# No end of phase between trees and padded attention; the padded attention's first work goes ahead of the trees' last turning

## What was changed

Both phases get a shared object, `PaddedHead`. It has the semaphores `q_full`, `q_in`, `s_full`, `b_full` and `b_in`, which were the padded phase's own, and helpers for the query product, the turning of the value bias, its product, the scores and their evictions.

- Between the two phases `end_phase()` is gone: the trees' semaphores are neither cleared nor given back there.
- In the trees' Block, PE does `project(0)`, the turning of the bias, `scores(0)` and the bias product after `norm_T(2)` and before `norm_T(3)`; ACT does `queries(0)` and the bias columns between the same two.
- `norm_T(3)` uses banks 2 and 3 in the place of 4 and 5, which now hold the scores of block 0.
- In the padded Block, PE begins with `project(1)` and ACT with `queries(1)`. DVE scales both sets of rows, masks block 0 and only then adds the bias product.
- New waits stand at the start of the padded Block on the trees' last semaphores: SP's load on `n_full`, PE's `project(1)` on `xT_in`, DVE's first mask and ACT's first weight split on `pads`.
- The two `nc.Block()` statements stay as they are.

```diff
                             norm_T(blk - 1)
+                    head.queries(act, 0)
+                    head.bias_columns(act)
                     norm_T(NB - 1)
@@ (TensorE, trees)
-                            transpose_pair(pe, 4 + u, xs4[:, 2 * u:2 * u + 2, :]).then_inc(n_full, 1)
+                            transpose_pair(pe, (4 if blk < NB - 1 else 2) + u, xs4[:, 2 * u:2 * u + 2, :]).then_inc(n_full, 1)
@@
                         if blk:
                             norm_T(blk - 1)
+                    head.project(pe, 0)
+                    pe.wait_ge(o_in, 2 * NB)
+                    head.turn_bias(pe)
+                    pe.wait_ge(xT_in, 2 * NB - 2)
+                    pe.wait_ge(keym, 1 + NB)
+                    head.scores(pe, 0)
+                    head.bias_product(pe)
                     norm_T(NB - 1)
@@ (SyncE, padded)
+                    sp.wait_ge(head.trees_n_full, 2 * NB)
                     sync_tail(sp)
@@ (ScalarE, padded)
                         if j == 0:
+                            act.wait_ge(head.pads, 1)
                             act.wait_ge(ld_w[LAST_LOAD[0]], 32 * LAST_LOAD[1])
...
-                    act.wait_ge(b_full, 1)
-                    act.activation(bv_cols, ps[:, 7, 0:KD * P].rearrange("p (k d) -> p k d", k=KD), ACT.Identity).then_inc(b_in, 1)
-                    queries(0)
-                    queries(1)
+                    head.queries(act, 1)
@@ (VectorE, padded)
                     dve.tensor_scalar(rowsA[:, 2:4, :], rowsA[:, 2:4, :], gate(3), None, ALU.mult).then_inc(scaled, 1)
-                    dve.wait_ge(b_full, 2)
-                    dve.tensor_tensor(rowsA[:, 1, :], rowsA[:, 1, :], ps[:, 7, 0:D], ALU.add).then_inc(scaled, 1)
...
                     dve.tensor_scalar(rowsF[:, 1:3, :], rowsF[:, 1:3, :], gate(4 + 3), None, ALU.mult).then_inc(ffn_scaled, 1)
+                    dve.wait_ge(head.pads, 1)
+                    mask(0)
+                    dve.wait_ge(b_full, 2)
+                    dve.tensor_tensor(rowsA[:, 1, :], rowsA[:, 1, :], ps[:, 7, 0:D], ALU.add).then_inc(scaled, 1)
                     dve.wait_ge(scaled, 2)
-                    mask(0)
@@ (TensorE, padded)
-                    pe.wait_ge(ld_att[1], 32)
-                    project(0)
-                    pe.wait_ge(ld_rowsA, 64)
-                    ... (the bias turned, its product)
-                    scores(0)
-                    project(1)
+                    pe.wait_ge(head.trees_xT_in, 2 * NB)
+                    head.project(pe, 1)
                     pe.wait_ge(scaled, 2)
@@
-        phase_trees(during_ffn2)
-        end_phase()
-        phase_padded_last(during_attn3)
+        head = PaddedHead()
+        phase_trees(during_ffn2, head)
+        phase_padded_last(during_attn3, head)
```

More of the change, by code:

```diff
@@ L2303, in decoder_kernel, with __init__, project, turn_bias @@
         pada = attw[:, 0].rearrange("p w k n -> p (w k n)")
-        def phase_trees(sync_tail):
+        class PaddedHead:
+            def __init__(self):
+                n = "L3a_"
+                self.q_full, self.q_in = psem(n + "q_full"), psem(n + "q_in")
+                self.s_full = psem(n + "s_full")
+                self.b_full, self.b_in = psem(n + "b_full"), psem(n + "b_in")
+                self.wq, self.wo = (attw[:, 1, i] for i in (0, 3))
+                self.bv_cols = kT[:, :, 0:P]
+            def project(self, pe, blk):
+                for m in range(KD):
+                    for k in range(KD):
+                        ins = pe.matmul(ps[:, m, :], self.wq[:, k, m * P:(m + 1) * P], xnT[:, k, blk * BLK:(blk + 1) * BLK],
+                                        start=(k == 0), stop=(k == KD - 1))
+                    ins.then_inc(self.q_full, 1)
+            def turn_bias(self, pe):
+                pe.wait_ge(ld_rowsA, 64)
+                for k in range(KD):
+                    ins = pe.transpose(ps[:, 7, k * P:(k + 1) * P], rowsA[:, 0, k * P:(k + 1) * P], ident[:, :])
+                ins.then_inc(self.b_full, 1)
+            def bias_product(self, pe):
+                pe.wait_ge(self.b_in, 1)
+                for k in range(KD):
+                    ins = pe.matmul(ps[:, 7, 0:D], self.bv_cols[:, k, :], self.wo[:, k, :], start=(k == 0), stop=(k == KD - 1))
+                ins.then_inc(self.b_full, 1)
+            def scores(self, pe, blk):
+                pe.wait_ge(self.q_in, blk * 2 + 2)
+                for u in range(2):
+                    for qt in range(2):
+                        for k in range(KD):
+                            ins = pe.matmul(ps[:, 4 + u, qt * SEQ:(qt + 1) * SEQ], qT[:, k, u * SEQ + qt * P:u * SEQ + (qt + 1) * P],
+                                            ctxT[:, k, blk * BLK + u * SEQ:blk * BLK + (u + 1) * SEQ], start=(k == 0), stop=(k == KD - 1))
+                    ins.then_inc(self.s_full, 1)
+            def queries(self, act, blk):
+                for m in range(KD):
+                    act.wait_ge(self.q_full, blk * 2 + (m + 1))
+                    act.activation(qT[:, m, :], ps[:, m, :], ACT.Identity, bias=qbias[:, 2 + m:3 + m], scale=D ** -0.5).then_inc(self.q_in, 1)
+            def bias_columns(self, act):
+                act.wait_ge(self.b_full, 1)
+                act.activation(self.bv_cols, ps[:, 7, 0:KD * P].rearrange("p (k d) -> p k d", k=KD), ACT.Identity).then_inc(self.b_in, 1)
@@ L2314, in phase_trees @@
+        def phase_trees(sync_tail, head):
             n = "L2f_"
@@ L2354, in phase_trees @@
             padi, padm = hbuf[:, 0:T].bitcast(I32), hbuf[:, T:2 * T]
+            head.trees_n_full, head.trees_xT_in, head.pads = n_full, xT_in, pads
             s_full, maxed, e_in = (psem(n + x) for x in ("s_full", "maxed", "e_in"))
@@ L2738, in norm_T @@
                             act.wait_ge(n_full, blk * 2 + (u + 1))
-                            store_T(act, xnT, 4 + u, blk, u).then_inc(xT_in, 1)
+                            store_T(act, xnT, (4 if blk < NB - 1 else 2) + u, blk, u).then_inc(xT_in, 1)
                     weights(Step(0, 0, 0, 0))
@@ L2922, in _, with phase_padded_last @@
                             norm_T(blk - 1)
+                    head.project(pe, 0)
[5 more added lines that the diff above has]
+                    head.bias_product(pe)
                     norm_T(NB - 1)
-        def phase_padded_last(sync_tail):
+        def phase_padded_last(sync_tail, head):
             n = "L3a_"
-            wq, wo = (attw[:, 1, i] for i in (0, 3))
-            bv_cols = kT[:, :, 0:P]
             ts4 = stage[:, :, :].rearrange("p a b -> p (a b)").rearrange("p (t d) -> p t d", t=4)
             v_tok = wbuf[:, 2].rearrange("p (t d) -> p t d", t=NT)
-            q_full = psem(n + "q_full")
-            q_in = psem(n + "q_in")
-            s_full = psem(n + "s_full")
+            q_in, s_full, b_full = head.q_in, head.s_full, head.b_full
             maxed = psem(n + "maxed")
@@ L2941, in phase_padded_last @@
             o_in = psem(n + "o_in")
-            b_full = psem(n + "b_full")
-            b_in = psem(n + "b_in")
             inv = psem(n + "inv")
@@ L3014, in _ @@
                 def _(act):
[L3015 to L3018, removed]
                     def exponentials(blk, u):
@@ L3067, in _ @@
                         if blk + 2 < NB:
-                            queries(blk + 2)
+                            head.queries(act, blk + 2)
                         high(blk)
@@ L3167, in _ @@
                 def _(pe):
[L3168 to L3173, removed]
                     def scores(blk):
-                        pe.wait_ge(q_in, blk * 2 + 2)
                         wait(pe, maxed, blk * 2)
[L3178 to L3183, removed]
+                        head.scores(pe, blk)
                     def turn(blk):
@@ L3237, in _ @@
                         if blk + 2 < NB:
-                            project(blk + 2)
+                            head.project(pe, blk + 2)
                     def hidden(blk):
```

## The program it belongs to

```python
# layer 2, feed-forward: three trees of experts give q, k, v
q, k, v = (_fff(x, ...) for t in "qkv")
attn = softmax(einsum('bqd,bkd->bqk', q, k) / sqrt(256)); ffn2 = attn @ v
x = x + tanh(g_ffn[2]) * ffn2
# layer 3, padded attention, on the normalised x and on ctx
q = layernorm(x) @ Wq + bq; k = ctx @ Wk + bk; v = ctx @ Wv + bv
scores = where(pad_mask == 0, -1e9, q @ k.T / sqrt(256))
out = layernorm(softmax(scores) @ v @ Wo + bo) * g0 + beta0
x = x + tanh(g_xattn[3]) * out
# layer 3, feed-forward (one expert), on the normalised x
x = x + tanh(g_ffn[3]) * (layernorm(x + relu(x @ w1 + b1) @ w2 + b2) * gamma + beta)
```

## Where the time went without the edit

| | us |
|---|---|
| three runs | 1568.17, 1569.21, 1570.72 |
| median | 1569.21 |
| the profiled execution's own time | 1568.48 |
| its span in the trace | 1566.8 |
| mean granted TensorE clock over the span | 0.945 of full speed |
| PE busy / DVE / ACT / POOL | 89% / 44% / 42% / 32% |
| trees' last instruction that counts as busy ends | 1386.70 |
| padded phase's first matmul starts | 1391.62 |

### One profiled run, no edit

How to read it: one execution, slowest core, us unless ns; L and a number is a source line. 1 busy time by engine, 2 the same in 40 slices (tenths; PEclk the granted TensorE clock), 3 DMA queues, 4 the chain that set the end, 5 groups by cost and what they waited for, 6 DMA issues and landing times. The chain is left out here.

```text
span 1566.8 us, 29003 instructions
## 1 busy us (share of the span) xinstructions
PE 1389.0 (89%) x9586; PEld 1121.1 (72%) x9587; DVE 685.2 (44%) x2234; ACT 660.4 (42%) x1482; POOL 505.8 (32%) x563
## 2 busy tenths in 40 slices
PE   5999987999999999889997999976677999868798
PEld 3566765789999997657775889964455777746687
DVE  4666734400000004457762500015852654437885
ACT  3255543144444442236654344434343444325452
POOL 4355541022222221032322022215407734322530
PEclk9799998999999999979998999986879999989899
DMA  8500005456665654000001846640034876110000
GB/s 284 166 2 1 2 1 179 157 169 200 194 210 191 204 195 129 0 14 15 15 15 48 265 145 193 213 139 1 0 133 160 264 244 212 44 54 1 1 27 27
DMA packets 114273, 176.92 MB, mean 113 GB/s; under 512 B 20571, under 2 KB 90861, under 8 KB 113529
## 3 DMA queue, kind: packets, MB, share of 16 engines
q1 hardware_dynamic: 103999, 147.40, 29.9%
q0 software_dynamic: 10176, 28.24, 5.1%
HBM read 136.21 MB, written 39.35 MB: 112 GB/s over the span
## 5 line engine op out<-in xcount | busy, mean ns | idle before, releaser
L1442 ACT ACTIVATE kT<-ps,b_sb 128x128 f32<-128x128 f32 x312 | 114.7, 368 | 155.7 <-PE ps L1557 134.7
L718 ACT ACTIVATE wbuf<-ps 128x512 f32<-128x512 f32 (+1 forms) x256 | 123.6, 542 | 84.8 <-PE ps L963 84.3
L1557 PEld LDWEIGHTS ps<-qT,wbuf 128*128 128x128 f32 x1248 | 145.4, 192 | 3.9 <-issue 1.9
L1557 PE MATMUL ps<-qT,wbuf 128*128 128x128 f32 x1248 | 145.7, 275 | 1.7 <-issue 1.7
L1567 PE MATMUL ps<-L0f_second,kT 128*128 x624 | 141.1, 379 | 0.0
L277 POOL TENSOR_TENSOR sm<-sm,mhalf 128x4 f32<-128x4 f32 (+1 forms) x40 | 42.8, 1069 | 266.7 <-DVE sm L272 266.7
L1567 PEld LDWEIGHTS ps<-L0f_second,kT 128*128 128x128 f32 x624 | 115.5, 190 | 14.1
L963 PE MATMUL ps<-nmT_r,sel_r 32*128 32x256 f32 (+1 forms) x512 | 110.1, 426 | 0.0
L765 DVE CUSTOM_DVE_ANT_0 ps<-ps,ts 128x128 f32<-128x128 f32 (+1 forms) x256 | 83.2, 391 | 46.2 <-PE ps L939 46.2
L768 DVE TENSOR_REDUCE nmax<-ps 128x2 f32<-128x512 f32 x128 | 80.5, 684 | 31.8 <-PE ps L939 31.7
L1968 ACT ACTIVATE kT<-ps,b_sb 128x128 f32<-128x128 f32 x152 | 55.6, 368 | 72.8 <-PE ps L2055 62.8
(11 more groups left out here) (458 smaller groups left out, 3152.0 us busy)
## 6 DMA issues: line engine op xcount, KB each, us to landing
wbuf<-in_L_w SPq DMA_DIRECT2D x66, 1024.0 KB, 5.1
tree_rows<-rt SPq DMA_DIRECT2D x3, 3151.0 KB, 23.1
prob<-tree_rows SPq DMA_DIRECT2D x69, 137.0 KB
tree_outputs<-probT SPq DMA_DIRECT2D x69, 128.0 KB
L0f_second<-in_L_w SPq DMA_DIRECT2D x8, 1024.0 KB, 11.8
ts<-in_L_b SPq DMA_DIRECT2D x58, 128.0 KB, 2.9
wbuf<-in_L_rec SPq DMA_DIRECT2D x3, 2048.0 KB, 9.0
expert_rows<-vbuf SPq DMA_DIRECT2D x2, 2048.0 KB, 10.5
```

The costliest lines, as they stand in the source:

```text
L718: act.activation(PT[:, k, :, q0:], ps[:, a_bank("ST", b, k), :].rearrange("p (h s) -> p h s", h=2)[:, :, q0:], ACT.Exp, scale=scale).then_ ...
L1442: act.activation(hs[:, f, :], hidden(f), func, bias=b1_sb[:, v, f:f + 1]).then_inc(h_in, 1)
L1557: ins = pe.matmul(hidden(f), first[v][:, kk, f * P:(f + 1) * P], xgT[:, kk, :], start=(kk == 0), stop=(kk == KD - 1))
```

## Measured

New time over old: 0.9919, so faster.

The changed kernel took 1556.34 us (median of 4 runs, 1554.88 to 1560.34), the kernel before beside it 1569.97: the ratio is 0.9919, 95% interval [0.9897, 0.9941]. The forecast was 1556.4. A later comparison of the same kernel in 6 more runs gave 1556.61 against 1568.59, 0.9927 [0.99, 0.9954]. The median was met within 0.1 us; whether the steps were met too, the trace has to tell, since single runs of one kernel lie up to 11 us apart (1549.65 to 1561.06 in the later six).

The account below looks back on a forecast made before the run. A chain of PE, ACT and DVE waits bounds the padded phase, so scores(1)'s start decides: 11.94 us moved under POOL's drain plus 0.85 for the second meeting, 12.8 off 1569.21, gives 1556.4 us; range 1553.5 to 1561.

Parts of the forecast that it names:

- Two meetings, of which only one goes: Border between trees and padded phase: the Block's own meeting stays, only end_phase's goes, worth 0.85 us.
- POOL's drain costs 83 ns for each indirect DMA: End of the trees' Block: 96 indirect DMAs keep POOL draining 7.93 us past its last power, to 1390.5.
- The cover: Trees' Block: moved work delays ACT's last eviction 3.1 us to 1389.8, hidden by POOL's drain until 1390.5, slack 0.7.
- DVE first: Start of padded Block: DVE's second scaling precedes POOL's first addition, takes 0.49 us; DVE ready at 1393.9, before PE asks.
- The port's rival: Start of padded Block: POOL's first addition holds up DVE's rowsF scaling, PE waits 0.9 us: 1557.3 us, chance 0.10.
- The clock: Start of padded phase: full clock expected; rival of half clock makes project(1) 6.54 us, total 1559.3, chance 0.15.
- The forecast's 12.8 us: Padded phase: scores(1) starts at 1395.2 in the place of 1407.98, and all behind it shifts by 12.8 us.
- The rest keeps its length: Stretch from scores(1) to the end of the span: stays at 158.8 us, or the forecast fails as a whole.
- The slower rival: Trees' ring of 69 steps: each step 0.25 us longer loses 17.3 us, total 1573.7 us, chance 0.03.

Follow-up runs that it names:

- one Block: Changed kernel with both phases put in a single nc.Block(), so no meeting or drain at the border: 1558.31 us, ratio 0.9935.
- The doubled `project(0)`: Changed kernel with the same eight matmuls of project(0) computed once more on PE in the trees' Block: 1558.19 us, ratio 0.9933.
- The first experiment: Kernel before with only the end_phase() between trees and padded attention taken out, nothing moved: 1566.52 us, ratio 0.9983.
- the early drain: Changed kernel with one more POOL drain behind the first of the attention's four powers, where POOL idles: 1556.19 us, ratio 0.9921.
- the halfway drain: Changed kernel with one more POOL drain between the 48 scatters and the 48 gathers: 1550.80 us in a single run.
- the kernel before with only the drain added: Kernel before with one more POOL drain behind the attention's first power, nothing else: 1566.50 us, ratio 0.9979.

## Looking back

### Why the prediction was right, step by step

- *Two meetings, of which only one goes.* Shown: line 2492 keeps its drains and release, and the experiment with the second meeting alone moves the start by 0.86 us (forecast 0.85).
- *POOL's drain costs 83 ns for each indirect DMA.* Read from two phases beforehand, shown by four experiments: 9.01 us in the pause, 1.11 at the end, 3.98 and 5.04 for the halves, 8.82 at the end of the kernel with one Block, where 7.93 again lie behind POOL's last instruction. That it starts to pay when the last power is done holds too: it pays whenever the next drain comes.
- *The cover.* The moved work ended 1.2 us before the drain, forecast 0.7. The forecast had laid durations end to end, while the groups' starts overlap in the trace. From the start of the bias product to that of `norm_T(3)`'s matmuls were 0.86 us (1390.61 to 1391.47), where I had put 1.13; from that of `scores(0)` to that of the bias product 3.53 (1387.08 to 1390.61) for 3.69; and `project(0)` started 0.87 behind `norm_T(2)` (1381.74 to 1382.61) for 1.06. Together, less 0.05 by which `scores(0)` came later behind `project(0)` (4.47 for 4.42), these account for the 0.5. The doubled `project(0)` shows that the cover ends where it was said to.
- *DVE first.* The second scaling took 0.48 us and not 1.37, since it stood directly behind the first: in the profile after it starts at 1395.05 and POOL's first addition at 1395.21.

```profile
1394.65 0.48 DVE L3137 TENSOR_SCALAR rowsA<-rowsA,gates 128x512 f32<-128x512 f32 x1 [5.58 <-PEq L2492]
1395.05 0.48 DVE L3185 TENSOR_SCALAR rowsF<-rowsF,gates 128x512 f32<-128x512 f32 x1
1395.45 0.41 DVE L3144 CUSTOM_DVE_ANT_0 prob<-ps,attw 128x256 f32<-128x256 f32 x1
```

  DVE was done with the bias addition at 1397.2, long before PE asked. POOL's first addition took 2.53 us, the next three 2.34 to 2.36. The port's rival, worked out beside the Trainium skill (SBUF — State Buffer, "SBUF: two separate sides"), did not come; its lock says only that the second one waits, and here that was POOL. The first experiment shows the same in the old order of work: there the scaling of `rowsF` started 0.06 us before POOL's fourth addition, took 0.48, and POOL's third and fourth together took 4.94 us, where the kernel before, with its scaling caught for 1.37, has 4.66.

```profile
1399.08 0.48 DVE L3142 TENSOR_SCALAR rowsF<-rowsF,gates 128x512 f32<-128x512 f32 x1
1396.83 4.94 POOL L2987 TENSOR_TENSOR x_tok<-x_tok,rowsA 128x1024 f32<-128x1024 f32 x2
```

  and in the kernel before

```profile
1396.79 4.66 POOL L2987 TENSOR_TENSOR x_tok<-x_tok,rowsA 128x1024 f32<-128x1024 f32 x2
```

- *The clock.* This is the term that was mis-sized. I gave 0.15 to a fall in the gap. Of the changed kernel's two profiles one had it, and so had the one with `end_phase` kept (gap 3.00 us, where the clock fell at 1392.8, 1.4 us into `project(1)`). The gaps were 2.14 and 2.15 us in the two profiles of the changed kernel, alike, and once the clock fell and once not; with 0.74 us (the three profiles of one Block) and 0.99 (the early drain, the halfway drain, the doubled projection) it stayed up every time. A fall costs 1.6 us at the border (15.38 against 13.76), and not the 2.9 that I took from the kernel before, since `project(1)` was at the low level for its first 3.3 us alone. The rule of the Trainium skill that was weighed for it (TensorE: Matmul & The Clock Gate, "What's actually happening") points the right way, but my strict reading of it, against any gap, is not what these six profiles show; the chance was mine. The forecast's 12.8 us hold with the clock up (12.7), and 11.1 with it down; a mean of the two would have been 11.9. Two profiles don't say how often the clock falls.
- *The rest keeps its length.* From `scores(1)` to the end were 158.8 us before and 157.8 and 158.2 after. In the other profiles it was 157.2 to 160.2, without the 4.4 us of the one Block's last drain. The five of 159.7 and more have 13.6 us of low clock between `scores(1)` and PE's last matmul; the kernel before and the changed one's first profile have 10.2, its second 13.6 too. The profiled executions still differ by only 8.2 us in span (1566.8 and 1558.6), while the border gave 11.1 and the stretch behind it 1.0. The missing 3.9 lie ahead of it, in work that the change doesn't touch: from POOL's last gather to its last power were 36.3 us before and 40.7 after, in which the clock fell for a while.

```profile
1344.70:1385.40 40.70, 34.13 (x176) 27.54 (x175) 25.08 (x94) 15.76 (x41) 3.99 (x4) 0.96 0.03 8
```

  In the second profile of the changed kernel it was 37.8, in that of the kernel before with only the drain added 39.7. This is the execution's spread and not the change, and it is as large as several of the effects measured here. That the median came out at the forecast to 0.1 us is luck within this spread: the interval allows 9 to 16 us.

The slower rival, a longer step in the trees' ring, didn't show: from the release before it to the last gather it took 198.7 us before, 197.6 and 198.3 after.

### What to carry to other kernels

Find out what a meeting waits for before you price its removal: list the queue instructions of its line, drains above all, as the idle engines' rows only name the one that released them. Work moved in front of a meeting is free as long as another engine's arrival covers it, and the measure of a border is the distance between two events of the same execution when executions differ by more than the gain. A cost that belongs to a queue is not saved by taking away the place where it is paid; it turns up at the next one, so put that one where the queue idles.

### What the hardware showed that I had not expected

- POOL's drain costs 82.6 to 83.8 ns for each indirect DMA issued since its last drain, in every place tried (the least and the most from 96 and from 38 of them, in the trees and in the phase at line 1731), though those DMAs were issued long before: 7.93 us for 96, the last issued 36 us before the last power, and the same 7.93 to within 0.01 in the eleven profiles that pay for the 96 in one drain. Without a drain POOL goes on computing at once.
- The price is kept for some 200 us, from the last gather (1344.0) to the last drain of the kernel (1548.5), and cost 4.4 us of the time there.
- Two gaps of the same length (2.14 and 2.15 us) before the same instruction led to a granted clock of 0.50 in one execution and 1.00 in another.
